# A selective state-space layer: the drives of two sequences made as transposes of products by token

## The chip, the core and the metric

One core of one Trainium2 chip. The metric is the time of one execution on the device in microseconds; the kernel has one core only.

## What is computed

x is 128 sequences x 128 steps x 512 channels, float32, with a conditioning vector per sequence. Cut to what matters:

```
ada = silu(c) @ ada_w.T + ada_b            # shift, scale, gate: 512 each
xn  = layernorm(x) * (1 + scale) + shift
x_in, z = split(xn @ in_proj_w.T)          # 1024 channels each
u   = silu(causal_conv4(x_in) + conv_b)
dt_r, B, C = split(u @ x_proj_w.T)         # 64, 16, 16
dt  = softplus(dt_r @ dt_proj_w.T + dt_proj_b)
h_t = h_(t-1) * exp(dt_t * A) + (dt_t * u_t) * B_t     # 16 states per channel
y_t = sum over n of h_t * C_t + u_t * D
out = x + gate * ((y * silu(z)) @ out_proj_w.T)
```

The "drive" is the second term of the recurrence, v * B with v = dt * u, for each of the 16 states n.

## The kernel before

**Tiling.** Four sequences (512 tokens) are a group; there are 32 groups. Channels lie on partitions, 8 blocks k of 128. A group has 64 units. Unit i has one pair of channel block k and sequence parity j, and four of the 16 states: i is cut into kq (two blocks each), nq (which four states), kb (which block of the two) and j. A unit scans 2 sequences x 4 states x 128 steps x 128 channels: sequence j by the drive that TensorE makes in PSUM (`drive`, two buffers, one per j) and sequence 2 + j by the drive that VectorE makes (`drive_v`). Four units with the same nq and kq are a stage; there are 16 stages in a group.

**One unit, engine by engine.** ScalarE makes the decays exp(dt * A): one ACTIVATE of 508 elements (four sequences of 127 steps) for each of the four states, so four per pair of units (`decay_tile`, L677), two per position h; `dec` has two buffers of two units each, so the decays made at positions h = 2c - 2 and 2c - 1 serve units 2c and 2c + 1 and wait for the scans of units 2c - 4 and 2c - 3. TensorE makes the drive of unit h + 2 at position h (`multiply_drive`, L577): one matmul with `vt`, v turned to tokens on partitions, as the stationary operand and `bd`, four diagonals diag(B) of the tokens side by side, as the moving one. It waits for the first scan of unit h, which frees the PSUM buffer. VectorE makes `drive_v` (L934) and runs two scans of 512 elements (L946), the first on `drive`, the second on `drive_v`. GpSimd multiplies both results by C (`weigh`, L1069, 1024 elements). TensorE adds them into `y` in PSUM with eight 128x128 transposes (`add_states`, L595); at position h it adds unit h - 1. Four transposes at the first unit of a block (L589) bring in u * D. The states' ring `hbuf` has four buffers.

**Fills.** All other products of TensorE are filled into two PSUM banks (`bank`) that alternate by their order in a written list. `lay` spreads the list over the positions by cost, PLAN[h] holds what TensorE issues at position h after the drive and the state transposes: z projections at h 0 to 11, turned x (L467) at 12 and 25, output products (L555) at 12 to 29, convolution products (L478) at 29 to 46, z (L494) at 47 to 60, x_proj (L505) at 49 to 52, dt of the next group (L521) at 53, turned B at 54, turned v (`vt`, `vtn`) at 9, 25, 42 and 58. Positions 57 and 61 to 63 have none. Each output product's four records are two matmuls of 512 columns: a float32 matmul shows as two MATMUL records, a transpose as one. A bank is freed by its reader: ScalarE copies or taps it one position later or more (ACT_AT), VectorE does the other convolution taps (L904) two positions later and finishes dt (L917) three or two later.

**ScalarE's order.** At each position: two decays, then the bank copies due there (z at 3, 6, 8, 10, 12; softplus of dt in three ACTIVATEs at 1, 4, 17, 21, 32, 35 and two at 54; turned x at 13 and 26, eight ACTIVATEs of 128 elements, L723; `vt` at 10, 26, 43, 59; convolution taps L731, or L747 and L748, at 32, 34, 36, 39, 41, 43, 45 and 47; turned B, L777, at 55), then the skip scaling, the roots and normalisation of the next x, and silu at 5, 42 and 49, each with a load of the activation table before and after.

**GpSimd's order.** The weighing of each unit; then the small norm steps, the four diagonals `make_diagonals` (L1086) at positions 56, 60, 1 and 5, v = dt * u (L1077), parts of the convolution and of the residual. B's turned tile `bt` (128 tokens x 2 sequences x 16) is copied once per group by `copy_b` (L777) after the diagonals of the group before have been made.

**SyncE.** It loads B and C rows broadcast to all partitions per stage, weights, x, gates and residuals, and stores outputs. The change does not touch it.

Of the kernel before, what the change touches and what calls it, by code (L numbers as in the profile page):

```python
# [5 lines left out]
P = 128  # L6
F32 = mybir.dt.float32
ALU = mybir.AluOpType
ACT = mybir.ActivationFunctionType
# [8 lines left out]
def mamba_program(nc, x, cond_t, ln_g, ln_b, ada_wt, ada_b, gate_b, in_proj_wt, conv_w, conv_b, x_proj_wt,  # L18
# [17 lines left out]
    assert T == P and TOK == 512 and D == 512 and K == 8 and N == 16 and XR < P and GROUPS % 2 == 0  # L36

# [57 lines left out]
    BD_AT = (END["bturn", 0] + 2, 60, 1, 5)  # L95
# [68 lines left out]
    with ExitStack() as ctx:  # L164
        def sb(name, shape):
            return ctx.enter_context(nc.sbuf_tensor(name, shape, F32))
# [4 lines left out]
        def sem(name):  # L171
            return ctx.enter_context(nc.semaphore(name))
# [22 lines left out]
        bt = sb("bt", [P, 2, N])  # L195
        bd = sb("bd", [P, NQ, 2, 4, T])
# [64 lines left out]
        s_bd = sem("b_diagonals_made")  # L261
# [188 lines left out]
        def _(pe):  # L450
# [116 lines left out]
            def multiply_drive(g, i):  # L567

                if i >= UNITS:
                    g, i = after(g), i - UNITS  # L570
                kq, nq, kb, j, k = parts(i)
                if nq == 0 and kb == 0 and j == 0:
                    wait_read(pe, *((g, ("vt", kq)) if kq else (before(g), ("vtn", 0))))
                if kq == 0 and kb == 0 and j == 0:
                    wait(pe, s_bd, upto(NQ, g, nq + 1))
                wait(pe, s_scan, upto(2 * UNITS, g, 2 * i - 3))
                pe.matmul(flat(drive[:, j]), vt[:, kq % 2, kb, j], flat(bd[:, nq, j]), start=True, stop=True) \  # L577
                    .then_inc(s_drv, 1)
# [88 lines left out]
        def _(act):  # L667
# [105 lines left out]
            def copy_b(g):  # L773
                b, used, n = fill_no(g, ("bturn", 0))
                wait(act, s_bd, upto(NQ, after(g)))
                wait(act, s_filled, n + 1)
                nc.scalar.activation(bt[:], bank[:, b, 0:HALF].rearrange("p (b r) -> p b r", b=2)[:, :, R:R + N],  # L777
                                     ACT.Copy).then_inc(s_free[b], 1)

# [46 lines left out]
            for n in range(4):  # L826
                decay_tile((0, 0), 0, n)

            def group(g, first, last):
                for h in range(UNITS):  # L830
                    if not (last and h >= UNITS - 2):
                        decay_tile(g, h // 2 + 1, 2 * (h % 2))
                        decay_tile(g, h // 2 + 1, 2 * (h % 2) + 1)
# [229 lines left out]
        def _(pool):  # L1063
# [15 lines left out]
            def make_diagonals(g, nq):  # L1079

                ga = after(g)
                if nq == 0:
                    b, used, _ = fill_no(g, ("bturn", 0))
                    wait(pool, s_free[b], used + 1)
                wait(pool, s_drv, upto(UNITS, ga, 4 * (nq + 1 - NQ)))
                nc.gpsimd.tensor_tensor(  # L1086
                    bd[:, nq],
                    ident[:].unsqueeze(1).unsqueeze(1).broadcast_to([P, 2, 4, T]),
                    bt[:, :, 4 * nq:4 * nq + 4].unsqueeze(3).broadcast_to([P, 2, 4, T]),
                    ALU.mult).then_inc(s_bd, 1)  # L1090

# [49 lines left out]
            make_diagonals((-1, 1), 0)  # L1141
            for k in range(2):
                make_v((0, 0), k)
            for nq in range(1, NQ):
                make_diagonals((-1, 1), nq)

            def group(g, first, last):
                for h in range(UNITS):
# [6 lines left out]
                    for nq in range(NQ):  # L1155
                        if h == BD_AT[nq]:
                            if h >= UNITS // 2 and not last:
                                make_diagonals(g, nq)
                            if h < UNITS // 2 and not first:
                                make_diagonals(before(g), nq)  # L1160
# [48 lines left out]
```

## Time and profile before

| | |
|---|---|
| median of 3 runs (range) | 8068.96 us (8067.84 to 8091.88) |
| the profiled execution, its time | 8085.9 us |
| its span in the profile | 8084.0 us |
| granted TensorE clock, mean | 0.976 of full speed |
| TensorE busy | 7342.7 us, 91% of the span |
| VectorE busy | 6919.9 us, 86% |
| GpSimd busy | 5927.9 us, 73% |
| ScalarE busy | 4674.8 us, 58% |

PE is TensorE's matmuls, PEld its weight loads (they overlap), DVE VectorE, ACT ScalarE, POOL GpSimd. The page gives busy time per engine over the one profiled execution, which is 17 us longer than the median. In a timeline row the first number is the start, the second the duration of what is merged into the row, and a bracket the engine's idle time before it and what ended that. A matmul's record is longer than the distance to the next one, since they are pipelined; the distance from start to start is what it takes up.

### The profile page before, as it was taken

The page shows a single profiled execution, that of the slowest core. Times are in us where ns is not written, and L with a number is a line of the kernel's source. Part 1 is how long each engine was busy: PE and PEld are TensorE (multiplying, and loading weights), DVE is VectorE, ACT ScalarE, POOL GpSimd, SP SyncE. Part 2 cuts the span into 40 slices and gives each one's busy share as a digit, 9 for nine tenths or more (in the row PEclk, how much of TensorE's full clock was granted, in tenths as well). Part 3 has the DMA queues.
Part 4 walks back from the last instruction along what each step waited for, and adds up shares of the span by engine and source line. Part 5 has one row for each costly group of instructions (what it writes and reads, how often), then busy time and mean ns, then how long its engine had stood idle before and what let it go on. Part 6 is the DMA issues. An engine that isn't in the chain of part 4 may idle for free.

```text
span 8084.0 us, 103864 instructions
## 1 busy us (share of the span) xinstructions
PE 7342.7 (91%) x30928; PEld 4274.5 (53%) x30928; DVE 6919.9 (86%) x7808; ACT 4674.8 (58%) x7452; POOL 5927.9 (73%) x3361
## 2 busy tenths in 40 slices
PE   7899999899999999999999899998999999999998
PEld 4555555555555555555555555555555555555554
DVE  5888888888888888888888888888888888888887
ACT  4656555566566555555655555555555565555554
POOL 4777777778777677777777777777767777777776
PEclk9999999999999999999999999999999999999999
DMA  3333433334433344333443333433334433344333
GB/s 133 126 123 139 146 135 132 122 136 150 147 129 132 127 143 145 135 122 131 138 151 139 125 125 139 146 136 132 128 128 150 146 130 122 138 140 149 124 131 121
DMA packets 493310, 1089.47 MB, mean 135 GB/s; under 512 B 30017, under 2 KB 293185, under 8 KB 427138
## 3 DMA queue, kind: packets, MB, share of 16 engines
q1 hardware_dynamic: 492674, 1081.95, 38.2%
q8 instruction: 282, 4.62, 0.2%
q14 instruction: 354, 2.90, 0.1%
HBM read 1045.93 MB, written 35.91 MB: 134 GB/s over the span
## 4 chain that ended last, share of the span: by engine, by line
PE 59%; DVE 16%; issue 14%; ACT 7%; POOL 3%; ACTq 0%; DVEq 0%; DMA 0%; POOLq 0%; SPq 0%
PE y L595 14%; PE drive L577 14%; PE bank L555 11%; DVE hbuf L946 10%; PE bank L478 9%; PE bank L494 8%; DVE u_mem L904 3%; POOL hbuf L1069 2%; DVE drive_v L934 2%; ACT dec L677 1%; PE bank L521 1%; ACT xnt L723 1%; ACT u_mem L748 1%; ACT x_res L747 1%; POOL v L1077 1%
## 5 line engine op out<-in xcount | busy, mean ns | idle before, releaser
L1069 POOL TENSOR_TENSOR hbuf<-hbuf,c_bc 128x1024 f32<-128x1024 f32 x2048 | 4826.5, 2364 | 1991.0 <-DVE hbuf L946 1984.5
L946 DVE TENSOR_TENSOR_SCAN hbuf<-dec,drive 128x512 f32<-128x512 f32 x2048 | 2484.7, 1213 | 694.4 <-PE drive L577 442.1
L677 ACT ACTIVATE dec<-dt,a_neg 128x508 f32<-128x508 f32 x4096 | 2635.6, 712 | 580.1 <-DVE hbuf L946 576.0
L595 PEld LDWEIGHTS y<-ident,hbuf 128*128 128x128 f32 x16384 | 1962.9, 144 | 1094.0 <-issue 911.8
L946 DVE TENSOR_TENSOR_SCAN hbuf<-dec,drive_v 128x512 f32<-128x512 f32 x2048 | 2446.5, 1195 | 0.0
L595 PE MATMUL y<-ident,hbuf 128*128 128x128 f32 x16384 | 2183.9, 278 | 99.2 <-POOL hbuf L1069 99.2
L577 PE MATMUL drive<-bd,vt 128*128 128x512 f32 x4096 | 2169.1, 612 | 107.9 <-DVE hbuf L946 102.4
L934 DVE TENSOR_TENSOR drive_v<-v_ps,b_bc 128x512 f32<-128x512 f32 x2048 | 1425.1, 696 | 108.0 <-issue 24.3
L478 PE MATMUL bank<-xnt,w_conv 128*128 128x512 f32 x2048 | 1036.7, 618 | 317.3 <-DVE u_mem L904 179.7
L577 PEld LDWEIGHTS drive<-bd,vt 128*128 128x128 f32 x4096 | 765.8, 194 | 1025.0 <-issue 788.3
L494 PE MATMUL bank<-wzo,xnt 128*128 128x512 f32 x2048 | 1004.3, 603 | 42.7 <-DVE dt L917 42.5
L555 PE MATMUL bank<-wzo,u_mem 128*128 128x512 f32 x2048 | 982.4, 598 | 59.3 <-ACT xnt L723 58.5
L478 PEld LDWEIGHTS bank<-xnt,w_conv 128*128 128x128 f32 x2048 | 347.2, 194 | 584.4 <-DVE u_mem L904 212.6
L687 ACT ACTIVATE dt<-bank 128x512 f32<-128x512 f32 x256 | 152.9, 597 | 648.2 <-PE bank L521 645.7
L715 ACT ACTIVATE zt<-bank 128x512 f32<-128x512 f32 x256 | 152.2, 595 | 641.1 <-PE bank L494 641.1
L731 ACT ACTIVATE u_mem<-bank,conv_c,conv_k 128x512 f32<-128x512 f32 x163 | 126.7, 778 | 676.1 <-PE bank L478 676.1
L555 PEld LDWEIGHTS bank<-wzo,u_mem 128*128 128x128 f32 x2048 | 348.7, 191 | 310.8 <-issue 238.0
L494 PEld LDWEIGHTS bank<-wzo,xnt 128*128 128x128 f32 x2048 | 352.5, 195 | 269.3 <-issue 214.1
L904 DVE SCALAR_TENSOR_TENSOR u_mem<-bank,conv_k,u_mem 128x508 f32<-128x508 f32 (+2 forms) x489 | 361.8, 740 | 47.5 <-ACT u_mem L731 29.9
L917 DVE SCALAR_TENSOR_TENSOR dt<-bank,dt 128x512 f32<-128x512 f32 x256 | 174.2, 680 | 247.1 <-ACT dt L691 247.1
L1077 POOL TENSOR_TENSOR v<-dt,u_mem 128x512 f32<-128x512 f32 x256 | 325.7, 1278 | 2.0 <-DVE dt L917 2.0
L747 ACT ACTIVATE gate_bc<-bank,conv_k 128x512 f32<-128x512 f32 x186 | 117.8, 684 | 316.7 <-PE bank L478 316.7
(80 smaller groups left out, 4563.8 us busy)
## 6 DMA issues: line engine op xcount, KB each, us to landing
c_bc<-bc_dram SPq DMA_DIRECT2D x512, 1024.0 KB, 4.7
b_bc<-bc_dram SPq DMA_DIRECT2D x512, 512.0 KB, 3.9
wzo<-in_in_proj_wt SPq DMA_DIRECT2D x62, 1024.0 KB, 6.5
wzo<-in_out_proj_wt SPq DMA_DIRECT2D x62, 1024.0 KB, 6.7
xs<-in_x SPq DMA_DIRECT2D x64, 512.0 KB, 3.8
gate_bc<-gate_rows_dram SPq DMA_DIRECT2D x128, 256.0 KB, 5.4
x_res<-in_x SPq DMA_DIRECT2D x128, 256.0 KB, 4.7
out<-x_res SPq DMA_DIRECT2D x128, 256.0 KB, 3.2
```

Source lines behind the costliest of these rows:

```text
L478: mm = pe.matmul(o, w_conv[:, kd, e * P:(e + 1) * P], xnt[:, kd], start=(kd == 0), stop=(kd == KD - 1))
L494: mm = pe.matmul(o, xnt[:, kd, b * T:(b + 1) * T], wzo[:, half, kd], start=(kd == 0), stop=(kd == KD - 1))
L555: mm = pe.matmul(o, u[1 - g[1]][:, k, b * T:(b + 1) * T], wzo[:, k // KH, k % KH], start=(k == 0), stop=(k == K - 1))
L577: pe.matmul(flat(drive[:, j]), vt[:, kq % 2, kb, j], flat(bd[:, nq, j]), start=True, stop=True) \
L595: mm = pe.matmul(y[:, kb, 2 * b + j], hbuf[:, i % HRING, b, n], ident[:], start=False, stop=end, is_transpose=True)
L677: nc.scalar.activation(dec[:, c % 2, :, n, 1:T], seq(dt[:, k % 4])[:, :, 1:T], ACT.Exp, scale=a_neg[:, k, 4 * nq + n:4 * nq + n + 1]).then ...
L747: nc.scalar.activation(taps[j], bank[:, b], ACT.Copy, scale=conv_k[:, e, DC - 2 - j:DC - 1 - j])
L904: t = dve.scalar_tensor_tensor(acc, seq(bank[:, b])[:, :, 0:T - back], conv_k[:, e, DC - 1 - back:DC - back], acc, ALU.mult, ALU.add)
L934: dve.tensor_tensor(drive_v[:], v_ps[:, kb, j].unsqueeze(1).broadcast_to([P, 4, T]), b_bc[:, s % 2, :, j], ALU.mult).then_inc(s_tt, 1)
L946: dve.tensor_tensor_scan(flat(hbuf[:, i % HRING, half]), flat(dec[:, c % 2, 2 * half + j]), flat(drive_v[:] if half else drive[:, j]), 0.0 ...
L1069: nc.gpsimd.tensor_tensor(hbuf[:, i % HRING], hbuf[:, i % HRING], c_bc[:, s % 2, :, j:SEQS:2].rearrange("p n b t -> p b n t"), ALU.mult).t ...
L1077: nc.gpsimd.tensor_tensor(v[:, k % 4], dt[:, k % 4], u[g[1]][:, k], ALU.mult).then_inc(s_v, 1)
```

## The change

The diagonals of B and their tile are gone. `bt` gets two buffers, one per parity of the group. ScalarE multiplies the turned v by B, token on partition, for each state and parity j and both blocks kb: one ACTIVATE of 2 x 128 elements with B's column as the scale operand, eight per stage, into `sv` with two buffers by stage. TensorE's drive of a unit is four 128x128 transposes of `sv` into the same PSUM place. The products for stage s + 1 are put ahead of the decays at positions 4s and 4s + 1, four ACTIVATEs at each; for the first stage of a new kq all eight stand at position 13 of 16. They wait until the drives of the stage two before have been made. Ahead of the first position the eight of stage 0 stand before the first decays.

```diff
--- before.py
+++ after.py
@@ -92,7 +93,9 @@
     assert len(FILLS) % 2 == 0
     NORM_AT = (2, END["turn", 1] + 4)
     SILU_Z0, SILU_B, SILU_C = 5, END["conv", 3] + 4, END["conv", 7] + 3
-    BD_AT = (END["bturn", 0] + 2, 60, 1, 5)
+
+    PRODUCTS_AT = {h: {0: (0, 1), 1: (2, 3)}.get(h % 4, ()) for h in range(12)}
+    PRODUCTS_AT.update({12: (), 13: (0, 1, 2, 3), 14: (), 15: ()})
 
     POOL_E = (1, 3, 5)
     DVE_E = (0, 2, 4, 6, 7)
@@ -192,8 +195,8 @@
-        bt = sb("bt", [P, 2, N])
-        bd = sb("bd", [P, NQ, 2, 4, T])
+        bt = sb("bt", [P, 2, 2, N])
+        sv = sb("sv", [P, 2, 2, 2, 4, P])
@@ -258,7 +261,7 @@
-        s_bd = sem("b_diagonals_made")
+        s_sv = sem("products_by_token_made")
@@ -571,11 +574,13 @@
                 kq, nq, kb, j, k = parts(i)
                 if nq == 0 and kb == 0 and j == 0:
                     wait_read(pe, *((g, ("vt", kq)) if kq else (before(g), ("vtn", 0))))
-                if kq == 0 and kb == 0 and j == 0:
-                    wait(pe, s_bd, upto(NQ, g, nq + 1))
+                s = i // 4
+                if kb == 0 and j == 0:
+                    wait(pe, s_sv, upto(4 * STAGES, g, 4 * s + 4))
                 wait(pe, s_scan, upto(2 * UNITS, g, 2 * i - 3))
-                pe.matmul(flat(drive[:, j]), vt[:, kq % 2, kb, j], flat(bd[:, nq, j]), start=True, stop=True) \
-                    .then_inc(s_drv, 1)
+                for n in range(4):
+                    mm = pe.transpose(drive[:, j, n], sv[:, s % 2, kb, j, n], ident[:])
+                mm.then_inc(s_drv, 1)
 
             def add_states(g, i):
                 if i < 0:
@@ -772,10 +777,25 @@
 
             def copy_b(g):
                 b, used, n = fill_no(g, ("bturn", 0))
-                wait(act, s_bd, upto(NQ, after(g)))
                 wait(act, s_filled, n + 1)
-                nc.scalar.activation(bt[:], bank[:, b, 0:HALF].rearrange("p (b r) -> p b r", b=2)[:, :, R:R + N],
+                nc.scalar.activation(bt[:, 1 - g[1]], bank[:, b, 0:HALF].rearrange("p (b r) -> p b r", b=2)[:, :, R:R + N],
                                      ACT.Copy).then_inc(s_free[b], 1)
+
+            def token_products(g, s, n):
+
+                if s == STAGES:
+                    g, s = after(g), 0
+                kq, nq = s // NQ, s % NQ
+                if n == 0:
+                    wait(act, s_drv, upto(UNITS, g, 4 * (s - 2) + 4))
+                    if nq == 0:
+                        wait_read(act, *((g, ("vt", kq)) if kq else (before(g), ("vtn", 0))))
+                        if kq == 0:
+                            wait_read(act, before(g), ("bturn", 0))
+                for j in range(2):
+                    a = nc.scalar.activation(sv[:, s % 2, :, j, n], vt[:, kq % 2, :, j], ACT.Copy,
+                                             scale=bt[:, g[1], j, 4 * nq + n:4 * nq + n + 1])
+                a.then_inc(s_sv, 1)
 
             def copy_v(g, what):
                 kind, kq = what
@@ -824,10 +844,15 @@
                 scale_skip((0, 0), k)
             copy_v(g, ("vtn", 0))
             for n in range(4):
+                token_products((0, 0), 0, n)
+            for n in range(4):
                 decay_tile((0, 0), 0, n)
 
             def group(g, first, last):
                 for h in range(UNITS):
+                    if not (last and h >= UNITS - 4):
+                        for n in PRODUCTS_AT[h % 16]:
+                            token_products(g, h // 4 + 1, n)
                     if not (last and h >= UNITS - 2):
                         decay_tile(g, h // 2 + 1, 2 * (h % 2))
                         decay_tile(g, h // 2 + 1, 2 * (h % 2) + 1)
@@ -1076,19 +1101,6 @@
                     wait(pool, s_u, upto(2, g, 2))
                 nc.gpsimd.tensor_tensor(v[:, k % 4], dt[:, k % 4], u[g[1]][:, k], ALU.mult).then_inc(s_v, 1)
 
-            def make_diagonals(g, nq):
-
-                ga = after(g)
-                if nq == 0:
-                    b, used, _ = fill_no(g, ("bturn", 0))
-                    wait(pool, s_free[b], used + 1)
-                wait(pool, s_drv, upto(UNITS, ga, 4 * (nq + 1 - NQ)))
-                nc.gpsimd.tensor_tensor(
-                    bd[:, nq],
-                    ident[:].unsqueeze(1).unsqueeze(1).broadcast_to([P, 2, 4, T]),
-                    bt[:, :, 4 * nq:4 * nq + 4].unsqueeze(3).broadcast_to([P, 2, 4, T]),
-                    ALU.mult).then_inc(s_bd, 1)
-
             def variances(g, m):
                 wait(pool, s_st, upto(8, after(g), 4 * m + 4))
                 nc.gpsimd.tensor_tensor(var_eps[:], moments[:, :, 1], consts[:, 0], ALU.add).then_inc(s_ln, 1)
@@ -1138,11 +1150,8 @@
             for m in range(2):
                 variances((-1, 1), m)
                 root((-1, 1), m)
-            make_diagonals((-1, 1), 0)
             for k in range(2):
                 make_v((0, 0), k)
-            for nq in range(1, NQ):
-                make_diagonals((-1, 1), nq)
 
             def group(g, first, last):
                 for h in range(UNITS):
@@ -1152,12 +1161,6 @@
                             variances(g, m)
                         if not last and h == NORM_AT[m] + 4:
                             root(g, m)
-                    for nq in range(NQ):
-                        if h == BD_AT[nq]:
-                            if h >= UNITS // 2 and not last:
-                                make_diagonals(g, nq)
-                            if h < UNITS // 2 and not first:
-                                make_diagonals(before(g), nq)
                     for gd, k in due(g, h, first, last, "dt", 3):
                         make_v(gd, k)
                     for gd, k in due(g, h, first, last, "dtn", 3):
```

## Rows read from the trace of the kernel before

**Rows 1.** The page, busy time of each engine: us (share of the span), instructions.
```profile
PE 7342.7 (91%) x30928; PEld 4274.5 (53%) x30928; DVE 6919.9 (86%) x7808; ACT 4674.8 (58%) x7452; POOL 5927.9 (73%) x3361
```

**Rows 2.** The page, the chain that ended last, by engine.
```profile
PE 59%; DVE 16%; issue 14%; ACT 7%; POOL 3%; ACTq 0%; DVEq 0%; DMA 0%; POOLq 0%; SPq 0%
```

**Rows 3.** TensorE's timeline, one filled unit: start, us, line, tiles, count.
```profile
3930.04 1.02 PE L577 MATMUL drive<-bd,vt 128*128 128x512 f32 x2
3930.90 1.04 PE L595 MATMUL y<-ident,hbuf 128*128 128x128 f32 x8
3931.77 1.88 PE L555 MATMUL bank<-wzo,u_mem 128*128 128x512 f32 x4
3933.49 1.02 PE L577 MATMUL drive<-bd,vt 128*128 128x512 f32 x2
```

**Rows 4.** VectorE's timeline, the first scans of units two apart, nothing else between.
```profile
3881.52 1.21 DVE L946 TENSOR_TENSOR_SCAN hbuf<-dec,drive 128x512 f32<-128x512 f32 x1
...
3887.52 1.21 DVE L946 TENSOR_TENSOR_SCAN hbuf<-dec,drive 128x512 f32<-128x512 f32 x1
```

**Rows 5.** Windows A, B, C, D: stretch, length, busy us (count) of each engine, clock.
```profile
3882.10:3963.40 81.30, 77.99 (x333) 45.60 (x332) 73.38 (x85) 41.54 (x77) 60.84 (x37) 1.00 0.52 177
3963.40:4038.70 75.30, 65.27 (x267) 37.19 (x266) 61.91 (x70) 45.74 (x68) 51.12 (x28) 0.98 0.27 95
4038.70:4092.40 53.70, 46.85 (x208) 27.91 (x206) 43.85 (x48) 33.05 (x51) 41.21 (x19) 0.97 0.35 120
4092.40:4130.90 38.50, 35.79 (x157) 21.30 (x158) 36.56 (x44) 25.65 (x40) 32.24 (x24) 1.00 0.43 153
```

**Rows 6.** Waits of VectorE over the span: us in total, times, longest.
```profile
DVE hbuf L946 <- PE drive L577: 442.1, 359, 4.8
...
DVE hbuf L946 <- ACT dec L677: 243.5, 177, 3.8
```

**Rows 7.** TensorE's timeline, four transposes (L589) and what follows them.
```profile
3909.32 0.60 PE L589 MATMUL y<-ident,u_mem 128*128 128x128 f32 x4
3909.75 1.04 PE L595 MATMUL y<-ident,hbuf 128*128 128x128 f32 x8
```

**Rows 8.** Tile bd, and TensorE's timeline after GpSimd's gapless work in C.
```profile
L1086 POOL TENSOR_TENSOR bd<-ident,bt x128: 1887/1900/1937, 97.6 to 7860.2; 128x1024 f32<-128x1024 f32 x128
...
4076.73 1.97 PE L595 MATMUL y<-ident,hbuf 128*128 128x128 f32 x8 [3.11 <-POOL hbuf L1069]
```

**Rows 9.** ScalarE's timeline, six decays; the group of L723 over the span.
```profile
3928.41 3.75 ACT L677 ACTIVATE dec<-dt,a_neg 128x508 f32<-128x508 f32 x6
...
L723 ACT ACTIVATE xnt<-bank,xn_shift,xn_scale 128x128 f32<-128x128 f32 x512 | 185.9, 467 | 128.4 <-PE bank L467 111.9 <-DVE xn_shift L1002 16.5
```

**Rows 10.** ScalarE's timeline, idle before dt4's softplus and the turned copies.
```profile
3907.80 0.60 ACT L687 ACTIVATE dt<-bank 128x512 f32<-128x512 f32 x1 [8.03 <-PE bank L521]
...
3939.43 2.90 ACT L723 ACTIVATE xnt<-bank,xn_shift,xn_scale 128x128 f32<-128x128 f32 x8 [3.02 <-PE bank L467]
```

**Rows 11.** Waits in stretch B.
```profile
ACT u_mem L731 <- PE bank L478: 21.4, 5, 5.4
```

**Rows 12.** Waits in stretch C.
```profile
DVE dt L917 <- ACT dt L691: 5.7, 2, 4.6
```

**Rows 13.** Stretch D: ScalarE's timeline, and VectorE's at unit 8.
```profile
4106.70 1.33 ACT L677 ACTIVATE dec<-dt,a_neg 128x508 f32<-128x508 f32 x2 [1.49 <-DVE hbuf L946]
...
4117.74 1.33 ACT L677 ACTIVATE dec<-dt,a_neg 128x508 f32<-128x508 f32 x2
...
4121.41 1.22 DVE L946 TENSOR_TENSOR_SCAN hbuf<-dec,drive 128x512 f32<-128x512 f32 x1 [1.56 <-ACT dec L677]
```

**Rows 14.** Windows around a fall of the clock, and one without products.
```profile
4087.40:4091.90 4.50, 4.50 (x29) 3.21 (x27) 2.78 (x4) 4.24 (x7) 4.50 (x3) 1.00 0.39 127
3991.30:3994.70 3.40, 1.23 (x7) 0.69 (x6) 2.53 (x3) 3.14 (x6) 2.72 (x2) 0.99 0.36 101
3994.70:3998.10 3.40, 3.40 (x9) 1.73 (x8) 0.66 (x1) 2.89 (x5) 3.16 (x3) 0.50 0.50 207
```

## The prediction

> **What bounds the kernel now.** I read the busy shares first [rows 1]: TensorE 91%, VectorE 86%, GpSimd 73%, ScalarE 58%. Three engines work hand over hand on one unit at a time: TensorE makes the drive of unit h+2 once the first scan of unit h has ended, VectorE scans, GpSimd weighs, TensorE adds. The longest member sets the pace, and the rest of the span is stalls. The chain that ended last [rows 2] is 59% TensorE and 16% VectorE.
>
> The timeline shows the pace. In a filled unit TensorE runs without a gap: drive 0.86 us, eight transposes 0.87, four records of a product 1.72, together 3.45 us from one drive to the next [rows 3]. VectorE, left alone, needs 6.00 us from a first scan to the second after it [rows 4], 3.00 per unit. So TensorE is the pacer by 0.45 us per unit wherever it has a product to fill in, and VectorE is next.
>
> One group of four sequences is 248.8 us; the windows [rows 5] cut it by unit: A (units 12 to 33, output products), B (34 to 49, convolution), C (50 to 63, x_proj and the next group's dt), D (0 to 11 of the next group). Units per stretch are 22, 16, 14, 12. VectorE is idle for 7.9, 13.4, 9.9 and 1.9 us in them. Waits over the whole span [rows 6]: its scans waited 442 us for drives and 244 us for decays.
>
> **The change, part by part.**
> *TensorE.* Each drive was two records of 512 columns, 0.86 us from its start to that of the next work [rows 3]. Now it is four transposes of 128x128. Four such in a row (L589) take 0.43 us from start to start, and eight 0.87 [rows 7], their weight loads beside them. Saving 0.43 us per unit, 0.43 x 2048 = 881 us of TensorE's 7343, leaving about 6460. That is the most the change can give on this engine; bounds: 0 (if loads from a new tile did not overlap) to 0.43, and I take 0.43, because the rows are of the same instruction.
> *The new pacer.* TensorE's filled unit becomes 3.45 - 0.43 = 3.02 us, level with VectorE's 3.00. VectorE's own work is unchanged, 6920 us: 73.4, 61.9, 43.9 and 36.6 us in A to D.
> *GpSimd.* 128 diagonals of 1.90 us go [rows 8], 243 us. Two per group lie in C, in a row of GpSimd work without a gap for which TensorE then waits 3.1 us; two in D, where they are covered.
> *ScalarE.* Eight ACTIVATEs of 128x256 with a scale operand per stage of four units, 4096 in all. None such is in the trace. Above: the decay, 508 elements with a scale operand, six in 3.75 us, so 0.61 us each [rows 9]. Below: 128 elements, 186 us / 512 = 0.36 each, with two operands, from PSUM [rows 9]. The slope between 508 and 128 is 0.65 ns an element, which would give 0.44; but the smaller one carries an operand more, so I take 0.40, ends 0.36 and 0.61. That is 51.2 us per group and 1640 in all: ScalarE goes from 4675 to 6315 us, from 146 to 197 us of each group.
>
> Where does this lie? ScalarE is in order, and the products stand before the decays of their position: four at each of h%4 = 0 and 1, all eight at h%16 = 13. Queued behind them are the decays (VectorE's scan waits), the bank copies (TensorE's next product waits) and softplus.
> A: before dt4 and the turned copies ScalarE sat 8.0 and 3.0 us idle [rows 10]; products go there. At h=13 eight (3.2 us) come between the copy of z1 tile 3 and two decays, and then delay the turned copies, for whose bank TensorE waits. Counted from the end of unit 11's first scan: bank filled 3.2, copied 3.7, products 6.9, decays 8.2, where scan 14 wants them at 7.9; turned bank free about 9.7, drive 15 at 11.2 of 11.5. Cost 1.0 us. Gain: from 81.3 to 73.4 plus 2.1 of the idle 7.9, so -5.8. Net -4.8.
> B: there the chain runs through a bank: fill (with two drives in it), copy or taps, next fill. Each drive gives its 0.43: 16 x 0.43 = -6.9. ScalarE waited 21.4 us for fills of the first taps alone, up to 5.4 at one [rows 11], and has 12.8 us more to do; at two places (h=45, h=48 and 49) the room is no larger than the products. I take one fifth as exposed, +2.6. Net -4.3.
> C: VectorE waits 5.7 us for softplus [rows 12], at the end of a gapless TensorE run with four drives: -1.7. The diagonals at h=56 and 60 give 1.9 and half of 1.9. Net -4.5.
> D: no gain, VectorE is 95% busy. ScalarE is dense [rows 13]: with t = 0 at the end of scan 3 (4106.7), the first position-4 decays 1.3, two copies 2.4, softplus 4.3 to 4.9, four products, decays 7.1 to 7.7 (scan 6 wants them at 7.1), the two roots, silu with its two table loads to 12.0, decays, copy, skip, decays to 15.6 (wanted at 13.2; before, 14.7, a stall of 1.6), products, decays, copy, normalise, products, decays to 23.3, wanted 21.8. Added stalls 0.3 + 0.8 + 1.6 = +2.7.
>
> Sum per group: -4.8 - 4.3 - 4.5 + 2.7 = -10.9 us. With 31 groups' worth (the first has no output products, the last no convolution) -338, plus 3 us before the first scan, where eight products stand in the chain: -335. From the profiled execution (span 8084.0, time 8085.9) that is 7751; this execution lies 17 us over the median of 8069, so I expect 7734 as a median.
>
> **The clock, weighed.** Its mean is 0.976, so some 5% of the time is at 1.2 GHz. It falls after TensorE has been mostly idle: 1.23 us of work in 3.4 us, then 0.50 in the next; while 4.5 us of drives and state transposes alone, without products, kept 2.4 GHz [rows 14]. After the change those units hold transposes only, 0.43 + 0.87 = 1.30 us in 3.00. *The Trainium skill (TensorE: Matmul & The Clock Gate, "Part 4: PE-mode transpose") says that transposes do not count as busy for the clock gate. No row here has transposes alone, so the trace can't say.* The sum above leaves the clock as it is.
>
> **Rivals.**
> 1. *The clock falls at each group's end* (chance 0.15). Units 61 to 63 have no product, so the engine is either idle or transposing for 9 us, and stays at 1.2 GHz into units 0 and 1. There a filled unit's 3.45 us of work (3.02 and the 0.43 of L589) would take twice as long: 3.5 us, and half a us of the next unit. About 4 us per group: 31 x 4 = 124, so 7860. For: 1.23 us of work in 3.4 [rows 14] already preceded a fall. Against: in those units TensorE has slack even at half clock, 2.6 of 3.00. *By the Trainium skill (TensorE: Matmul & The Clock Gate, Part 4) this is the case to expect.*
> 2. *More than I count is freed* (0.15). If ScalarE's products all hide and VectorE keeps a third of its 33 us idle per group: -22 x 31 = -682, so 7390. For: VectorE's waits name drives most. Against: rows 13, no room for products in D.
> 3. *ScalarE, in order, becomes the bound* (0.20). Place: fill, late copy, late bank, late next product, late drive. Gains without exposure are 5.8 + 6.9 + 4.5 = 17.2 us per group, product time 51.2. I count 6.3 us exposed, 12%; from 34% on the kernel is slower than before. At 40% it is +3.3 x 31 + 3, 8174. For: D's share is 2.7 of 9.6, 28%, and ScalarE will be 85% busy in lumps of 3 to 6 us. Against: 103 us idle per group now, nearly all of it waiting for TensorE's fills. Of this 0.20, 0.08 ends still faster, 0.03 the same, 0.09 slower.
> 4. That the drives don't get shorter: excluded but for a few per cent, inside case 3.
>
> **Numbers.** The forecast has 0.50, at 7735, its own range 7620 to 7850. Range 7540 to 8000: it takes in rival 1, the product's upper end in part, and the faster-than-before part of rival 3; rival 2's far half and the slower cases are left out. No difference means within 0.3%, about 24 us, which is also what a measurement can tell. Faster 0.50 + 0.15 + 0.15 + 0.08 = 0.88, same 0.03, slower 0.09.
>
> **What would show it.** L577 as 8192 transposes, busy about 1250 us in place of 2169, TensorE near 6450. VectorE's busy time unchanged and its share up to about 90%; it, not TensorE, leads the chain. The new ACTIVATEs 0.40 us apart, ScalarE 6300 us, 81%. "DVE hbuf waits for ACT dec" up from 244 to some 350 to 450 us, with the increase at units 6, 8, 10 and 14; "waits for PE drive" down from 442 to under 200. GpSimd 5685. The filled unit 3.0 to 3.1 us in stretch A. Wrong would be: decay waits over 800 us (rival 3), a granted clock under 0.95 with falls around unit 0 (rival 1), or 3.45 us still from drive to drive.

## The result and the profile after

The changed kernel takes 7934.7 us (median of 4 runs, 7927.6 to 7940.0), the kernel before beside it 8071.5; the ratio is 0.9825, 95% interval 0.9806 to 0.9844. So it is faster by 137 us, where 335 were forecast: the direction held, the size was less than half, and 7935 lies in the range of 7540 to 8000 but outside the forecast's own 7620 to 7850.

The page of the changed kernel: busy time, the chain by engine, and the groups of the drive (L582), its weight loads, and the products (L796).

```profile
PE 6658.8 (84%) x35024; PEld 4497.9 (57%) x35024; DVE 6894.8 (87%) x7808; ACT 6277.9 (79%) x11548; POOL 5704.2 (72%) x3233
...
PE 31%; ACT 26%; DVE 21%; issue 18%; POOL 3%; ACTq 1%; DVEq 1%; DMA 0%; SPq 0%; POOLq 0%
...
L582 PEld LDWEIGHTS drive<-ident,sv 128*128 128x128 f32 x8192 | 1044.1, 147 | 1466.2 <-issue 806.6
L796 ACT ACTIVATE sv<-vt,bt 128x256 f32<-128x256 f32 x4096 | 1725.2, 500 | 13.8 <-PE drive L582 13.7
L582 PE MATMUL drive<-ident,sv 128*128 128x128 f32 x8192 | 1314.6, 285 | 390.5 <-DVE hbuf L971 383.1
```

The work moved as the sum had it [rows 1]: ScalarE 6278 us (6315 forecast), GpSimd 5704 (5685), VectorE as before. TensorE has 6659, 200 more than forecast; its mean clock went from 0.976 to 0.957. TensorE still leads the chain, with 31% in place of 59% [rows 2], where VectorE was forecast to lead; VectorE has 21%, and ScalarE, 7% before, has 26%.

The waits over the span, VectorE's first:

```profile
DVE hbuf L971 <- ACT dec L682: 358.5, 248, 6.7
DVE hbuf L971 <- PE drive L582: 333.7, 220, 3.5
...
PE bank L481 <- DVE u_mem L929: 294.6, 124, 5.5
```

Against [rows 6]: waits for drives fell by 108 us only, waits for decays rose by 115. And TensorE now waits 294.6 us for VectorE's convolution taps, 179.7 before: the time that the shorter drives left over became a wait.

**Unit by unit.** The distance from one first scan to the next, read from VectorE's timeline and averaged over groups 2 to 30 (counted from 1), cuts the difference by place. It is called the length of the unit whose scan comes first; so a wait ahead of the scan of unit 6, say, lengthens unit 5. D is units 0 to 11, A 12 to 33, B 34 to 49, C 50 to 63, in us per group; the other kernels are the experiments below. The windows of [rows 5] end about one unit earlier, so the lengths differ from theirs (unit 33, 5.6 us, lay in B there); the units at the seams (11, 33, 49 and 63) are as long before as after, to 0.05 us, so the differences can be compared with the forecast's.

```
                                    D      A      B      C      all
before                            41.0   83.5   72.5   52.7   249.7
after                             44.2   79.9   71.4   48.9   244.3
x1 no products                    41.0   77.4   70.0   47.8   236.2
x2 before, no diagonals           41.1   83.9   71.5   50.7   247.2
x3 before, transposes alone       41.1   77.1   70.6   48.9   237.6
x4 x2 with idle products          44.6   88.6   71.9   51.6   256.7
y1 after, taps early              44.2   82.1   69.7   49.8   245.8
y2 after, products spread         41.8   78.4   71.2   49.1   240.5
y3 y2, silu later                 39.9   82.7   71.3   49.0   242.9
y4 after, filler transposes       44.2   80.1   70.4   48.9   243.6
y5 after, filler matmuls          44.2   80.1   70.2   48.9   243.4
y6 y2, taps early                 41.8   80.3   69.7   48.7   240.5
y7 y2, filler transposes          41.8   77.6   68.3   49.2   236.9
y8 before, taps early             41.2   87.7   72.9   51.7   253.5
```

Forecast and measured, after against before: D +2.7 and +3.2, A -4.8 and -3.6, B -4.3 and -1.1, C -4.5 and -3.8. Over half of what is missing is in B.

### The profile page after: what moved, and what is told of

Same layout as the page of the kernel before. It is cut to its first block, busy times and chain, and to the rows that moved or that the text cites. A ratio compares the mean times of both kernels' runs of the same rounds, so it can differ in the third digit from the quotient of the medians.

```text
span 7938.2 us, 116490 instructions
## 1 busy us (share of the span) xinstructions
PE 6658.8 (84%) x35024; PEld 4497.9 (57%) x35024; DVE 6894.8 (87%) x7808; ACT 6277.9 (79%) x11548; POOL 5704.2 (72%) x3233
## 4 chain that ended last, share of the span: by engine, by line
PE 31%; ACT 26%; DVE 21%; issue 18%; POOL 3%; ACTq 1%; DVEq 1%; DMA 0%; SPq 0%; POOLq 0%
DVE hbuf L971 13%; PE bank L481 9%; PE y L600 8%; ACT dec L682 8%; ACT sv L796 8%; PE bank L558 7%; PE drive L582 4%; DVE u_mem L929 3%; DVE drive_v L959 2%; POOL hbuf L1094 2%; PE bank L497 2%; ACT xnt L728 1%; DVE stats L910 1%; ACT u_mem L701 1%; POOL v L1102 1%
## 5 line engine op out<-in xcount | busy, mean ns | idle before, releaser
L682 ACT ACTIVATE dec<-dt,a_neg 128x508 f32<-128x508 f32 x4096 | 2671.7, 712 | 214.1 <-DVE hbuf L971 212.7
L600 PE MATMUL y<-ident,hbuf 128*128 128x128 f32 x16384 | 2242.2, 282 | 61.8 <-POOL hbuf L1094 61.5
L582 PEld LDWEIGHTS drive<-ident,sv 128*128 128x128 f32 x8192 | 1044.1, 147 | 1466.2 <-issue 806.6
L796 ACT ACTIVATE sv<-vt,bt 128x256 f32<-128x256 f32 x4096 | 1725.2, 500 | 13.8 <-PE drive L582 13.7
L582 PE MATMUL drive<-ident,sv 128*128 128x128 f32 x8192 | 1314.6, 285 | 390.5 <-DVE hbuf L971 383.1
L481 PE MATMUL bank<-xnt,w_conv 128*128 128x512 f32 x2048 | 1085.4, 643 | 448.8 <-DVE u_mem L929 294.6
L558 PE MATMUL bank<-wzo,u_mem 128*128 128x512 f32 x2048 | 1017.6, 616 | 183.3 <-ACT xnt L728 149.1
L929 DVE SCALAR_TENSOR_TENSOR u_mem<-bank,conv_k,u_mem 128x508 f32<-128x508 f32 (+2 forms) x489 | 359.9, 736 | 39.2 <-ACT u_mem L736 27.7
L524 PE MATMUL bank<-xdbl,w_dt 128*128 128x512 f32 x512 | 268.6, 617 | 30.5 <-ACT u_mem L813 30.5
```

Source lines behind the costliest of these rows:

```text
L481: mm = pe.matmul(o, w_conv[:, kd, e * P:(e + 1) * P], xnt[:, kd], start=(kd == 0), stop=(kd == KD - 1))
L558: mm = pe.matmul(o, u[1 - g[1]][:, k, b * T:(b + 1) * T], wzo[:, k // KH, k % KH], start=(k == 0), stop=(k == K - 1))
L582: mm = pe.transpose(drive[:, j, n], sv[:, s % 2, kb, j, n], ident[:])
L600: mm = pe.matmul(y[:, kb, 2 * b + j], hbuf[:, i % HRING, b, n], ident[:], start=False, stop=end, is_transpose=True)
L682: nc.scalar.activation(dec[:, c % 2, :, n, 1:T], seq(dt[:, k % 4])[:, :, 1:T], ACT.Exp, scale=a_neg[:, k, 4 * nq + n:4 * nq + n + 1]).then ...
L796: a = nc.scalar.activation(sv[:, s % 2, :, j, n], vt[:, kq % 2, :, j], ACT.Copy, scale=bt[:, g[1], j, 4 * nq + n:4 * nq + n + 1])
```

## The experiments

### Each part alone

**x1**, the changed kernel without the running products:

```diff
-                    if not (last and h >= UNITS - 4):
-                        for n in PRODUCTS_AT[h % 16]:
-                            token_products(g, h // 4 + 1, n)
...
-                if kb == 0 and j == 0:
-                    wait(pe, s_sv, upto(4 * STAGES, g, 4 * s + 4))
```

> The changed kernel without ScalarE's running products: the eight of stage 0 and eight of stage 1 are made once and all drives transpose those, so the drives' values are not the reference's. Theory A (the products are exposed only where the unit-by-unit comparison shows a loss: units 5, 7, 9, 13 to 15, 45, 61, 5.7 us per group; stretch B gains little because its chain runs through VectorE's taps): 7935 - 5.7 x 31 = about 7758, stretch B about 70.5 us. Theory B (the products make ScalarE late at the convolution's fills, and this ate the drives' gain there): stretch B falls to about 66 us and the time to about 7600.

Measured: 7683.5 us, ratio 0.9513 (0.9494 to 0.9532), 75 us below theory A. The products cost the changed kernel 0.9825 - 0.9513 = 3.1%, about 250 us, or 8.2 per group by the table, not the 6.3 of the prediction. Against theory B, stretch B is still 70.0: without any product it gains 2.5 us, not 6.9.

**x2**, the kernel before without the running diagonals:

```diff
-                    for nq in range(NQ):
-                        if h == BD_AT[nq]:
...
-                    wait(pe, s_bd, upto(NQ, g, nq + 1))
+                    wait(pe, s_bd, NQ)
```

> The kernel before with the four diagonals made once, at setup, so the drives use the B of the first group. Theory A (one diagonal per group was in the chain, the one before unit 60): 8071 - 1.9 x 31 = about 8012, stretch C down by 1.9 us. Rival (GpSimd's work was covered): 8071. Other rival (both diagonals in C and one in D count): about 7900.

Measured: 8028.1 us, ratio 0.9942 (0.9920 to 0.9965), 47 us. Stretch C is 1.9 us shorter, all of it at one unit: 60 falls from 4.86 to 2.96 us, one diagonal of 1.90 [rows 8]. Theory A holds, to within the interval. In the profiled execution B is 1.0 us shorter too, with less time at 1.2 GHz in units 40 to 45 (3.2 us per group for 5.4), and A 0.4 longer.

**x3**, the kernel before with its drives as transposes:

```diff
-                pe.matmul(flat(drive[:, j]), vt[:, kq % 2, kb, j], flat(bd[:, nq, j]), start=True, stop=True) \
-                    .then_inc(s_drv, 1)
+                for n in range(4):
+                    mm = pe.transpose(drive[:, j, n], vt[:, kq % 2, kb, j], ident[:])
+                mm.then_inc(s_drv, 1)
```

> The kernel before with each drive as four transposes of the turned v itself (no product with B in these drives), the diagonals still made and not read. This is TensorE's part alone. Theory A: the gain of the shorter drives is about 8 us per group, nearly all in A and at unit 54, so about 7820 (x1 plus one diagonal per group). Rival (0.43 us per unit wherever TensorE led, B too, 17 us per group with C and A): about 7600.

Measured: 7720.9 us, ratio 0.9553 (0.9536 to 0.9570), 361 us, which is 11.6 for each of 31 groups, and 12.1 per group by the table: between the two numbers, and both missed. By stretch 0, -6.4, -2.0 and -3.8, where the prediction had 0, -5.8, -6.9 and -1.7.

**x4**, x2 with ScalarE's products made for nobody:

```diff
+        sv = ctx.enter_context(nc.sbuf_tensor("sv", [P, 2, 2, 4, 2, P], mybir.dt.bfloat16))
...
+                for j in range(2):
+                    a = nc.scalar.activation(sv[:, s % 2, j, n], vt[:, kq % 2, :, j], ACT.Copy,
+                                             scale=bt[:, g[1], j, 4 * nq + n:4 * nq + n + 1])
```

> The kernel before with x2's diagonals made once (one tile), and the 4096 products made at the places of the changed kernel into a bfloat16 tile that nobody reads; TensorE waits for them as in the changed kernel, its drives are matmuls with the first group's diagonal. ScalarE's part alone under the slow TensorE. Theory A (the same collisions with the decays as in the changed kernel, 5.7 us per group): 8012 + 177 = about 8190. Rival (with TensorE as the pacer ScalarE's lateness is covered except in D): 8012 + 3 x 31 = about 8105.

Measured: 8297.9 us, ratio 1.0262 (1.0243 to 1.0281), 3.2% over x2, so about 258 us. Neither number fits: the products cost in total about the same behind the slow TensorE as behind the fast one (250 us), more than either theory had. Part of that is chance, for the places differ: D, A, B and C grow by 3.5, 4.7, 0.4 and 0.9 us over x2, and by 3.2, 2.5, 1.4 and 1.1 from x1 to the changed kernel. (Its products are written as bfloat16, for room; one takes 499 ns, the changed kernel's 500.) On the way from before over x3 and x1 to the changed kernel the steps are -361 us for the transposes, -0.4% or -32 for the diagonals, +250 for the products. That they add up to the whole is no test, since each step ends where the next begins; the tests are x2 (47 us for the diagonals alone) and x4.

### Where the products stand

A lump is a run of ACTIVATEs with nothing between them, for which all that is queued on ScalarE behind them has to wait. **y2**, the changed kernel with other places for the products:

```diff
+        at = {1: (0, 0, 1, 1), 2: (2, 2, 3, 3) if kq == 0 else (2, 3, 4, 5), 3: (6, 7, 8, 9),
+              4: ((10, 11, 11, 12), (11, 11, 12, 13), (12, 12, 13, 13), (12, 12, 13, 13))[kq]}
+        for s in range(1, 5):
+            for n in range(4):
+                PRODUCTS_AT[16 * kq + at[s][n]].append((4 * kq + s, n))
...
                     if not (last and h >= UNITS - 2):
                         decay_tile(g, h // 2 + 1, 2 * (h % 2))
                         decay_tile(g, h // 2 + 1, 2 * (h % 2) + 1)
+                    for s, n in PRODUCTS_AT[h] if h != after_copies else ():
+                        if not (last and s == STAGES):
+                            token_products(g, s, n)
```

> The changed kernel with the products' places alone changed: behind the position's decays, one or two states per position over up to four positions, never eight ACTIVATEs between two pairs of decays. Theory A (what the products cost is lumps in front of decays and copies): the products cost 252 us in the changed kernel (0.9825 against 0.9513 of x1), 8.2 per group, 3.2 of it in D where ScalarE is full, 5 in A, B and C; the 5 shrink to about 1, so 7935 - 4 x 31 = about 7810, units 13 to 15 back near x1's 2.96, 3.15, 3.03, unit 61 at 2.96, D still near 44. Theory B (ScalarE's total is what costs): no change, 7935.

Measured: 7813.0 us, ratio 0.9674 (0.9658 to 0.9691): 7810 was expected. Theory B is out, since ScalarE does the same work (6283 us). Unit 61 is back from 3.82 to 2.99 us, unit 9 from 4.55 to 2.97. That the number was hit is luck, though, for the gain lies elsewhere than forecast. D fell by 2.4, to 41.8, where 44 was expected: it was lumps there as well, and only unit 7 (5.48 us) still waits. A, B and C together fell by 1.4 us only, where 4 was expected: units 13 to 15 gave 2.5 and unit 61 0.8, but units 23, 36, 51 and 54, where products now stand behind the decays, grew by 0.8, 0.4, 0.6 and 0.3, and units 35, 40 and 42 by about 0.5 each. Against x1, 130 us of the products' 250 are left.

What a lump does is plain in TensorE's timeline of the changed kernel, at positions 12 and 13, where eight products stand ahead of the turned copies:

```profile
3823.67 1.04 PE L470 MATMUL bank<-ident,xs 128*128 128x128 f32 x8
3829.00 2.08 PE L558 MATMUL bank<-wzo,u_mem 128*128 128x512 f32 x2 [4.29 <-ACT xnt L728]
3830.86 1.06 PE L582 MATMUL drive<-ident,sv 128*128 128x128 f32 x4
3831.72 1.14 PE L600 MATMUL y<-ident,hbuf 128*128 128x128 f32 x8
3832.69 1.88 PE L558 MATMUL bank<-wzo,u_mem 128*128 128x512 f32 x4
3834.41 0.60 PE L582 MATMUL drive<-ident,sv 128*128 128x128 f32 x4
```

TensorE waits 4.29 us, and then runs two records of a product in 2.08 us and a drive in 1.06, which take 1.02 and 0.60 at full clock: the clock fell in the idle time (0.51 of full speed from 3829 to 3832 us, 1.00 from 3822 to 3824). ScalarE's side of the same moment, where the products begin right behind the copy of z1 tile 3:

```profile
3822.56 0.60 ACT L720 ACTIVATE zt<-bank 128x512 f32<-128x512 f32 x1 [1.02 <-PE bank L497]
3823.05 3.29 ACT L796 ACTIVATE sv<-vt,bt 128x256 f32<-128x256 f32 x8
3826.25 1.31 ACT L682 ACTIVATE dec<-dt,a_neg 128x508 f32<-128x508 f32 x2
3827.47 2.87 ACT L728 ACTIVATE xnt<-bank,xn_shift,xn_scale 128x128 f32<-128x128 f32 x8
```

VectorE loses 0.74 us at unit 14 to the decays and 1.07 at unit 15 to the drive behind that wait:

```profile
3827.65 1.22 DVE L971 TENSOR_TENSOR_SCAN hbuf<-dec,drive 128x512 f32<-128x512 f32 x1 [0.74 <-ACT dec L682]
...
3831.96 1.22 DVE L971 TENSOR_TENSOR_SCAN hbuf<-dec,drive 128x512 f32<-128x512 f32 x1 [1.07 <-PE drive L582]
```

**y3**, y2 with one lump of its own moved:

```diff
-    SILU_Z0, SILU_B, SILU_C = 5, END["conv", 3] + 4, END["conv", 7] + 3
+    SILU_Z0, SILU_B, SILU_C = 14, END["conv", 3] + 4, END["conv", 7] + 3
```

> y2 with silu of z's first half (and its two table loads) moved from position 5 to 14. Theory A (D is a lump too: 4.5 us of silu between decays): D falls from 44.2 to below the 41.0 of the kernel before, since unit 7's stall of 1.8 us goes as well; about 4 us per group under y2, 7690. Theory B (D is full whatever the order): within 20 us of y2.

Measured: 7883.7 us, ratio 0.9760 (0.9744 to 0.9777), 71 us slower than y2. Half of theory A came true: D falls to 39.9, below the kernel before, unit 7 from 5.48 to 3.04. But A rises by 4.3, 2.8 of it at unit 15 and 1.5 at unit 22: 4.5 us of silu found no gap there either. Since y3 takes work out of D and not only out of its order, it can't tell whether D was full; y2 can, where D fell by 2.4 us with the same work in it. Here moving a lump lost more where it went than it gave where it had stood.

### The clock

In units 40 to 45 TensorE waits for a bank several times per group. Of the kernel before, 9 of the 29 groups have no time at 1.2 GHz there and take 28.95 us, 20 have some and take 32.67; a line through all says 0.47 us more for each us at 1.2 GHz. The groups without such time agree within 0.13 us, and the others lie the further above them the more of it they have, so the difference goes with the clock. **y4** gives TensorE something to do in that wait:

```diff
+                for _ in range(4 if kind == "gt" and k in (1, 2, 3) else 0):
+                    for b in range(SEQS):
+                        pe.transpose(o[:, b * T:(b + 1) * T], zt[:, k // KH, b, k % KH * P:(k % KH + 1) * P], ident[:])
                 for b in range(SEQS):
                     mm = pe.transpose(o[:, b * T:(b + 1) * T], zt[:, k // KH, b, k % KH * P:(k % KH + 1) * P], ident[:])
```

and the same in `turn_v` for vt 3.

> The changed kernel with four extra rounds of the same four transposes (1.72 us) ahead of the gated turns 1, 2, 3 and the turned v 3, that is where TensorE then waits for a bank in units 40 to 45; the results are the same. Theory A (idle time there lets the clock fall, and each us at 1.2 GHz costs 0.5 us; transposes keep it up): about 9.2 us at half clock per group in units 40 to 45 fall to 3, 3 us per group less, less up to 0.5 for the later copies: about 7860. Theory B (transposes don't keep the clock up): clock as before, 7935 or somewhat slower. Theory C (the clock costs nothing, the wait for VectorE's taps decides): 7935 to 7960.

**y5** has `pe.matmul(..., start=True, stop=True)` in its place, two rounds.

> As y4, with two rounds of the same as plain float32 matmuls with the identity (1.72 us as well) in place of the four rounds of transposes. Theories A and B: about 7860, with the time at half clock in units 40 to 45 down from 9.2 to about 3 us per group. Theory C: 7935 to 7960.

Measured: y4 7912.1 us, ratio 0.9799 (0.9782 to 0.9815); y5 7904.2 us, 0.9790 (0.9774 to 0.9806). 23 and 30 us under the changed kernel, where theory A had 75; y4's interval overlaps that of the changed kernel, and y5's ends where it begins, so the gain is small and only just resolved. **y7** is y4's edit on y2:

> y2 with y4's extra rounds of transposes where TensorE waits for a bank. If the clock is a cost of its own beside the products' places: the time at half clock in units 40 to 45, 7.4 us per group in y2, falls to about 2, and the time by 20 to 40 us, to about 7785. If the two overlap: 7813.

Measured: 7707.4 us, ratio 0.9542 (0.9526 to 0.9558), 106 us under y2, four times the expectation. Length of units 40 to 45 and the time of it at 1.2 GHz, us per group (overlap of the stretches with the granted clock's falls, 29 groups):

```
             length   at 1.2 GHz
before        31.5       5.4
after         31.0       9.2
x1            28.5       5.8
y4            30.2       2.4
y5            30.0       2.1
y2            29.8       7.4
y7            27.3       0.0
```

The windows of units 40 to 45 in one group, for the changed kernel and for y7 (length, busy time of PE, PEld, DVE, ACT, POOL, then the granted clock):

```profile
4170.50:4202.40 31.90, 24.74 (x99) 16.36 (x98) 20.20 (x22) 27.81 (x45) 20.98 (x12) 0.79 0.24 85
```

```profile
4043.80:4071.80 28.00, 25.34 (x156) 18.44 (x155) 20.26 (x23) 24.92 (x38) 18.97 (x11) 1.00 0.27 96
```

Clock 0.79 in the first, with TensorE idle for 7.2 us; 1.00 in the second, with more records and a stretch 3.9 us shorter. TensorE's busy time over the whole span, y2 and then y7:

```profile
PE 6688.9 (86%) x35024; PEld 4491.6 (58%) x35024; DVE 6894.7 (88%) x7808; ACT 6283.2 (80%) x11548; POOL 5708.6 (73%) x3233
...
PE 6780.8 (88%) x37072; PEld 4637.5 (60%) x37072; DVE 6891.6 (89%) x7808; ACT 6288.6 (82%) x11548; POOL 5701.6 (74%) x3233
```

Theory A is right on the clock: work in the waits keeps it up, and C is out by y7. Theory B is out: rounds of transposes kept the clock as well as rounds of matmuls (2.4 and 2.1 us left). This case's runs, with float32 transposes, do not agree with the sentence of the Trainium skill (TensorE: Matmul & The Clock Gate, "Part 4: PE-mode transpose") by which transposes don't count as busy.

Theory A's price is right only where nothing else changes. Units 40 to 45 got back 0.8 and 1.0 us in y4 and y5 for about 7 us less at 1.2 GHz, and 2.5 us in y7 for 7.4 less. Part of the gain is paid back: the copy that ScalarE waits for comes later, with its decays queued behind it. In y4 VectorE's waits for decays grow from 1.2 to 2.0 us and from 0.4 to 1.5, so unit 41 grows from 4.28 to 5.09 us and unit 45 from 4.01 to 4.53. In y7 the wait for decays in unit 43 grows from 0.9 to 2.6 us and the unit from 4.19 to 5.72 in the same way, so the payback doesn't explain why y7 gains so much more over y2 than y4 over the changed kernel; that stays open. Over its whole span y7 has 256 us less at 1.2 GHz than y2 (406 for 662) and takes 106 less.

The other place is unit 12 to 17: no time at 1.2 GHz before, 5.1 us per group after, 1.8 in y2, and none in x1 and x3. At the groups' ends (units 0 to 2) 13 of 29 groups of the changed kernel run partly at 1.2 GHz, 2 of 29 before, and take 11.98 us, like the others: there it costs nothing.

### Stretch B: is VectorE's order the bound?

**y1**, the changed kernel; **y8**, the kernel before; **y6**, y2, all with

```diff
-                    for gd, e in due(g, h, first, last, "conv", 2):
+                    for gd, e in due(g, h, first, last, "conv", 1):
                         for j in range(3 if e in DVE_E else 0):
```

> The changed kernel with VectorE's three convolution taps one position earlier (h+1 in place of h+2 after the fill). Theory A (in stretch B the chain runs through VectorE's order: scan, taps, bank free, product, drive; so the shorter drives change little there): the bank is free up to 3 us earlier, TensorE's waits for the taps (294.6 us in the changed kernel) fall below 150, and the time by 3 to 5 us per group, to about 7815. Theory B (the ScalarE's first tap comes no earlier, so VectorE waits for it in place of TensorE): no gain or a loss, 7930 to 8050, with VectorE's wait for L736 up from 28 us to over 150.

> The kernel before with the taps one position earlier. Theory A: VectorE's order holds stretch B there too, though TensorE's longer drives cover a part: 2 to 4 us per group, 7970 to 8020. Theory B: no gain or a loss, 8070 to 8200.

> y2 (products spread) with the taps one position earlier. Theory A: again 3 to 5 us per group below y2, about 7690. Theory B: at y2's 7813 or above, up to 7930.

Measured: y1 7977.6 us, 0.9879 (0.9862 to 0.9895); y8 8203.0 us, 1.0148 (1.0129 to 1.0166); y6 7813.9 us, 0.9674 (0.9658 to 0.9690), equal to y2. Theory B's ranges hold y1 and y6; y8 is slower by 3 us than the upper end of its own. VectorE's waits in y1:

```profile
DVE u_mem L929 <- ACT u_mem L736: 347.0, 131, 14.9
DVE hbuf L971 <- ACT dec L682: 265.0, 179, 6.7
DVE hbuf L971 <- PE drive L582: 161.9, 128, 3.5
```

TensorE's wait for the taps fell from 294.6 to 169.1 us, and VectorE's wait for ScalarE's first tap rose from 27.7 to 347.0. Theory A falls, theory B's mechanism is what is seen: the taps were not late for want of a place in VectorE's order. (That y1's stretch B is 1.7 us shorter in the table is no gain: A is 2.2 longer, since the wait now stands at unit 32, 8.31 us for 3.74.) The chain of the fills runs on, whoever waits at its end.

## Why the prediction was wrong in size

**The step that failed** is B's: "Each drive gives its 0.43: 16 x 0.43 = -6.9". The transposes alone give 2.0 there (x3), 2.5 with the diagonals gone (x1). Three things, by units, x1 against before:
- Units 34, 36 to 39, 46, 47 and 49 have the same length in before, x1, x2, x3 and after: 3.42, 3.43, 5.03, 2.96, 3.03, 5.69 (5.60 in after), 3.03 and 3.03 us. There VectorE's own scans and taps set the pace: it is idle for at most 0.11 us in each, 0.3 in unit 46. These are 8 of 16 units, and 3.4 of the 6.9 us. I had VectorE's floor for B as a total, 61.9 us, and took a uniform gain above it; the floor is met unit by unit.
- Units 40 to 45, where the chain does run through TensorE, give 3.0 us. At equal clock it might be more: 28.5 holds 5.8 us at 1.2 GHz, and at half a us each an estimate is 25.6 without, against 28.95. The 0.43 per unit (2.6) is there.
- In units 33 to 37 x1's clock falls where it never did before: 20 of x1's 29 groups take 23.9 us there, the 9 without a fall 22.3, all of before 22.7. In the changed kernel 3 of 29 groups have such a fall.

In the changed kernel the products take 1.4 of the 2.5 us back, so B's net is -1.1 for -4.3.

**The clock** is the second step: I weighed it and put it at nothing. It goes from 393 us at 1.2 GHz over the span to 683, and half of that comes with the shorter drives (538 in x1), half with the products. The shorter drives' half lies mostly in units 33 to 37 and 0 to 2, and in the latter it is free. The products bring time at 1.2 GHz in units 12 to 17 (none in x1, 5.1 us per group after) and 40 to 45 (5.8 in x1, 9.2 after), and take some of it away in 33 to 37. At 0.3 to 0.5 us each, what is new since the kernel before in these two places (5.1 and 3.8 us) comes to 3 to 4 us per group, or some 110 us in all. That is an estimate, and no loss beside the others: it is mostly a part of the products' 8.2. Of it y4 and y5 got back 23 and 30 us. It is near rival 1's price, at another place and by another mechanism: not transposes bring the falls (more of them took the falls away in y4 and y7) but waits of TensorE, as the 4.29 us behind the lump. The rival's own place, units 61 to 1, has falls, and they are free.

**The products** are the third: 6.3 us per group exposed was forecast, 8.2 measured.
- D has +3.2 for +2.7, with the stalls where the working had them: unit 5 +0.8 (0.3), 7 +0.8 (0.8), 9 +1.6 (1.6).
- A has 2.5 for 1.0. Units 13 to 15 take 12.1 us, 10.9 before, but 9.1 in x1. The +1.0 was right against the kernel before and wrong beside the gain counted with it, which the lump took away too.
- B has 1.4 for 2.6.
- C has 1.1 for 0: eight products at unit 61 cost 0.85, as at 13, and I had not walked through that one.

As a rival (ScalarE in order becomes the bound) this is the right mechanism at 16% of the products' 51 us, far from 34%.

**Right** were 0.40 us per product (0.40 from start to start, 1725 us in all by the page), TensorE's pace in a filled unit of stretch A, 3.03 us after, and x1's A gain of 6.1 for 5.8. From drive to drive, in the changed kernel:

```profile
3864.71 0.60 PE L582 MATMUL drive<-ident,sv 128*128 128x128 f32 x4
...
3867.74 0.60 PE L582 MATMUL drive<-ident,sv 128*128 128x128 f32 x4
```

C's gain before the products (x1) is 4.9 us for a forecast of 4.5, and this is partly luck: the turn at unit 54 gives 2.3 for 1.7, one diagonal gives 1.90 where 2.85 was counted, and unit 51 gives 0.6 that wasn't forecast. The waits' signs were right and the decays' size too (358 us for 350 to 450), the drives' was not: 334 us where under 200 was said, nearly all of it in units 12 to 15 and 40 to 45.

In sum, per group, forecast and measured: transposes -14.4 and -12.1, diagonals -2.8 and -1.5 to -2.5, products +6.3 and +8.2. All three were off in the same direction, and a difference of larger terms carries their errors whole.

## What to carry to other kernels

A cut of x us per unit on the engine that leads the average is worth x only in the units that it leads: list the units' lengths one by one first, and where another engine's floor is met the cut is worth nothing. Work added to an engine that runs in order costs by where it stands and not only by its total: here the same 4096 instructions in other places were worth 122 of the 250 us that they cost, and the kernel with them spread and TensorE kept at work in its waits takes 7707 us, 0.954 of the kernel before. When a change leaves TensorE waiting for longer, look at its longest waits: the clock may fall in them. Where TensorE leads, up to about half of each us at 1.2 GHz is lost (0.47 in units 40 to 45 before), and filling the waits gives back less than that where it delays the next copy (0.12 in y4, 0.34 in y7).

## What the runs showed of the hardware

- Redundant float32 transposes, 1.72 us of them in each of four waits of a group, held TensorE's clock as redundant matmuls did: time at 1.2 GHz in units 40 to 45 from 9.2 to 2.4 and 2.1 us per group.
- Work added on a busy engine made the kernel faster: y7 has 92 us more of TensorE's busy time than y2 (6781 against 6689) and takes 106 us less.
- A float32 transpose of 128 columns takes 0.11 us of TensorE, a float32 matmul's 512 columns 0.86 in two records: four transposes cost half of the matmul that does the same with a diagonal.
